# Loads, norms, experts and memory attention merged into fewer blocks

### What does this kernel compute?

```python
x = x + null_attention(layernorm(x), ctx, Wq, Wkv, null_kv, Wout, ln_scale, ln_bias)
#   16 heads over 64 context rows and one null row; its output is normed, scaled, shifted
x = x + block(layernorm(x), ...)      # causal attention, then 8 experts, top 2
#   h = relu(xe @ w1[e]);  y += gate[e] * (h @ w2[e])
x = x + memory_attention(ctx, layernorm(x), mask, b)
#   K, V = split(ctx); softmax(Q K^T / sqrt(32) + b + mask) V, 8 heads of 32
x = x + local_layers(layernorm(x), ...)   # 6 layers, the long part
```

### Which lines change?

The block of the first loads, the general norm function and the separate last norm are gone. The first block of null attention loads, norms x and projects K and V, each under its own semaphore. The hardware loops are unrolled, with the staging copies left out; the output's norm of batch b-1 runs within batch b. The experts are one block with weights split an expert ahead. Memory attention is one block over sixteen tiles with both norms, ordered by a table of times for each engine; the values carry a column of ones that gives the row sums, and mask and bias come in as a rank-1 product on TensorE. The diff, cut:

```diff
-        constants(nc, mem, w)                      # and setup_exponent, layer_norm, normalise
 # null_attention: first block
+                sp.dma_start(ident[:], w["ident"]).then_inc(ident_in, 16)
+                sp.dma_start(contexts[:], w["ctx"].rearrange("b m d -> m b d")).then_inc(ctx_in, 16)
+                sp.dma_start(wkv[:, :, 0:INNER], wkv_in[:, :, 0:INNER]).then_inc(k_in, 16)
+                sp.dma_start(x_all[:].rearrange("p b (t d) -> p b t d", t=T), w["x"].rearrange("b (t p) d -> p b t d", p=P)).then_inc(x_in, 16)
+                sp.dma_start(wkv[:, :, INNER:2 * INNER], wkv_in[:, :, INNER:2 * INNER]).then_inc(v_in, 16)
                 sp.dma_start(wq[:], w["Wq"].rearrange("(c p) n -> p c n", p=P)).then_inc(wload, 16)
...
             @block.tensor
             def _(pe):
-                pe.wait_ge(wload, 16 * 9)
+                pe.wait_ge(ident_in, 16)
+                pe.wait_ge(ctx_in, 16)
...
+                pe.wait_ge(k_in, 16)
...
+                pe.wait_ge(v_in, 16)
...
             @block.vector
             def _(dve):
-                dve.wait_ge(wload, 16 * 9)
-                for b in range(B):
-                    nc.vector.tensor_copy(vs[M:MN, b], null_v[M:MN, None, :].to_broadcast([1, HEADS, DH])).then_inc(setup, 1)
-                    nc.vector.tensor_copy(kTs[:, :, b, M:MN], null_k[:, None, :].to_broadcast([P, INNER // P, 1])).then_inc(setup, 1)
+                dve.wait_ge(x_in, 16)
+                for n in range(NT):
+                    nc.vector.bn_stats(stats[:, n], tile(x_all, n)).then_inc(stats_done, 1)
...
+                for n in range(NT):
+                    nc.vector.tensor_scalar(tile(xn, n), tile(x_all, n), mv[:, n, 0:1], rstd[:, n:n + 1], ALU.subtract, ALU.mult).then_inc(xn_done, 1)
                 for n in range(2 * B):
                     dve.wait_ge(v_full, n + 1)
                     nc.vector.tensor_copy(vs[0:M, n // 2, 8 * (n % 2):8 * (n % 2) + 8, :],
                                           bank[6 + n % 2][0:M, :].rearrange("p (h d) -> p h d", h=8)).then_inc(v_read, 1)
+                dve.wait_ge(wload, 16 * 7)
+                for b in range(B):
+                    nc.vector.tensor_copy(vs[M:MN, b], null_v[M:MN, None, :].to_broadcast([1, HEADS, DH])).then_inc(setup, 1)
+                    nc.vector.tensor_copy(kTs[:, :, b, M:MN], null_k[:, None, :].to_broadcast([P, INNER // P, 1])).then_inc(setup, 1)
 # null_attention: batches
+            if k == 2:
+                attention.append(("post", 0))
+            if k == 4:
+                attention.append(("scale", 0))
+        def sums_of(dve, b):
+            yb = y[:, b].rearrange("p (t d) -> p t d", t=T)
+            for t in range(T):
+                nc.vector.bn_stats(stats[:, t], yb[:, t]).then_inc(post_done, 1)
+            for t in range(T):
+                dve.wait_ge(post_done, t + 1)
+                nc.vector.bn_aggr(mv[:, t], stats[:, t]).then_inc(post_mv, 1)
+            dve.wait_ge(post_mv, T)
+            nc.vector.tensor_scalar(rstd[:, 0:T], mv[:, 0:T, 1], 1e-6, None, ALU.add).then_inc(post_var, 1)
+        def scale_of(dve, b):
+            yb = y[:, b].rearrange("p (t d) -> p t d", t=T)
+            dve.wait_ge(post_pow, 1)
+            for t in range(T):
+                nc.vector.tensor_scalar(yb[:, t], yb[:, t], mv[:, t, 0:1], rstd[:, t:t + 1], ALU.subtract, ALU.mult).then_inc(scaled, 1)
+        def add_of(engine, calls, b):      # * ln_scale, + ln_bias, + x_all: three tensor_tensor of 128x1024
...
-        with nc.Fori(0, B) as b:
+        for b in range(B):
+                @block.gpsimd
+                def _(pool):
+                    if b > 0:
+                        pool.wait_ge(post_var, 1)
+                        nc.gpsimd.tensor_tensor(rstd[:, 0:T], rstd[:, 0:T], half[:, 0:T], ALU.pow).then_inc(post_pow, 1)
+                        add_of(pool, nc.gpsimd, b - 1)
...
-                    nc.vector.tensor_copy(xn_b[:], xn[:, b]).then_inc(xin, 1)
-                    nc.vector.tensor_copy(kT[:], kTs[:, :, b]).then_inc(kv_in, 1)
-                    nc.vector.tensor_copy(v[:], vs[:, b]).then_inc(kv_in, 1)
...
-        normalise(nc, mem, y, y, 1e-6, True)
+                sums_of(dve, B - 1)        # and on GpSimd the power
+                scale_of(dve, B - 1)
+                add_of(dve, nc.vector, B - 1)
 # experts: w1, w2 of experts 0 and 1 loaded, those of expert 0 split ahead of gating; then one block
-        with nc.Fori(0, E // 2 - 1) as pair:
-            body(pair, False)
-        body(E // 2 - 1, True)
+        jobs = [(e, b) for e in range(E) for b in range(B)]
+        for m in range(len(jobs) + 1):
+            if m < len(jobs):
+                order += [("part", NF * m + f) for f in range(NF)]
+                if m % B == 1 and m // B < E - 1:
+                    order += [("split", 2 * (m // B + 1)), ("split", 2 * (m // B + 1) + 1)]
+            if m >= 1:
+                order += [("add", T * (m - 1) + t) for t in range(T)]
 # memory_attention: one block (its inputs are loaded during the experts)
+MEMORY_TIMES = {
+    "PE": {"xT": [-300, -270], "scores": [0, 250, 500, 750], "probT": [215, 465, 715, 965], "values": [320, 570, 820, 1070]},
+    "ACT": {"xn": [-380], "xT": [-290, -260], "exp": [130, 380, 630, 880], "probT": [240, 490, 740, 990], "out": [1420]},
+    "DVE": {"stats": [-560], "shift": [-480], "max": [60, 310, 560, 810], "values": [400, 650, 900, 1150], "stats2": [1250], "shift2": [1330]},
+    "POOL": {"pow": [-520], "add": [440, 690, 940, 1190], "pow2": [1290]},
+}
+        pe_order, act_order, dve_order, pool_order = (in_time(MEMORY_TIMES[engine], {}, 1000, B) for engine in ("PE", "ACT", "DVE", "POOL"))
+                    elif kind == "scores":       # TensorE
+                        pe.wait_ge(xt_read, DC * b + DC)
+                        if n > 0:
+                            pe.wait_ge(s_read, n)
+                        for r in range(R):
+                            nc.tensor.matmul(bank[r][:, 0:DC * M], ones[:], row[:, b].rearrange("p c m -> p (c m)"), start=True, stop=False, skip_group_check=True)
...
+                    elif kind == "probT":        # TensorE
+                        pe.wait_ge(exp_done, n + 1)
...
+                    elif kind == "max":          # VectorE
+                        nc.vector.tensor_reduce(s4, scores, AX, ALU.max).then_inc(s_max, 1)
+                        dve.wait_ge(s_max, n + 1)
+                        nc.vector.tensor_tensor(p4, scores, s4[:, :, :, None].to_broadcast([P, R, DC, M]), ALU.subtract).then_inc(s_read, 1)
+                    elif kind == "values":       # VectorE; GpSimd then adds o to x_all
+                        nc.vector.reciprocal(total[:, :, :, None], heads[:, :, :, MD:MV]).then_inc(o_recip, 1)
...
+                    elif kind == "stats2":       # VectorE, the norm ahead of the local layers
+                        dve.wait_ge(added, T * n + T)
+                        sums(n, 1, stats2_done, aggr2_done, var2_done)
-        layer_norm(nc, mem, w)
```

### What did one profiled run look like?

How to read it: one execution, slowest core, us unless ns; L and a number is a source line. 1 busy time by engine, 2 the same in 40 slices (tenths; PEclk the granted TensorE clock), 3 DMA queues, 4 the chain that set the end, 5 groups by cost and what they waited for, 6 DMA issues and landing times. The chain is left out here.

```text
span 4279.1 us, 88046 instructions
## 1 busy us (share of the span) xinstructions
PE 3824.9 (89%) x34412; PEld 3123.7 (73%) x34412; DVE 2650.7 (62%) x5056; ACT 2045.9 (48%) x3751; POOL 1877.1 (44%) x1647
## 2 busy tenths in 40 slices
PE   5885898299963799999999999999999999999996
PEld 2654454288852688888888888888888888788885
DVE  2536654644455676677667766767667766766663
ACT  0332455022211555556555655555556555655552
POOL 0000222000002665666665665656656656666561
PEclk9887787599975899999999999999999999999998
DMA  2000000000000200021002100111002100211001
GB/s 87 1 0 11 1 1 1 21 26 33 0 12 33 69 24 24 20 67 44 19 23 57 53 24 22 38 50 40 23 24 64 43 22 24 58 42 31 23 19 54
DMA packets 101724, 131.02 MB, mean 31 GB/s; under 512 B 28492, under 2 KB 73838, under 8 KB 100718
## 3 DMA queue, kind: packets, MB, share of 16 engines
q1 hardware_dynamic: 100830, 121.79, 10.3%
q10 hardware_dynamic: 528, 4.19, 0.2%
HBM read 63.76 MB, written 4.19 MB: 16 GB/s over the span
## 5 line engine op out<-in xcount | busy, mean ns | idle before, releaser
L1965 POOL TENSOR_TENSOR l_norm<-l_norm,l_minus_half 128x16 f32<-128x16 f32 x192 | 600.8, 3129 | 38.5 <-DVE l_norm L2014 27.1
L1746 PE MATMUL psum<-l_wq_hi,l_xT_hi 128*128 128x512 f32 x1152 | 509.8, 443 | 16.3 <-DVE l_xT_lo L1996 13.7
L1962 POOL TENSOR_TENSOR l_qr<-l_qr,l_rot 128x512 f32<-128x512 f32 x384 | 503.8, 1318 | 44.2 <-DVE l_qr L2005 23.1
L1956 POOL TENSOR_TENSOR l_rot<-l_raw,l_turn 128x256 f32<-128x256 f32 x384 | 286.0, 745 | 519.6 <-ACT l_raw L1887 494.4
L1748 PE MATMUL psum<-l_wq_hi,l_xT_lo 128*128 128x512 f32 x1152 | 457.8, 397 | 0.0
L1747 PE MATMUL psum<-l_wq_lo,l_xT_hi 128*128 128x512 f32 x1152 | 456.2, 396 | 0.0
L1910 ACT COPY l_probT<-psum 128x512 f32<-128x512 f32 x384 | 220.8, 589 | 437.1 <-PE psum L1789 437.0
L1886 ACT ACTIVATE l_sq<-psum 128x512 f32<-128x512 f32 x384 | 229.5, 598 | 300.8 <-PE psum L1748 288.4
L1819 PE MATMUL psum<-l_wo,l_oT 128*128 128x256 f32 x1536 | 347.1, 379 | 0.8 <-ACT l_oT L1915 0.8
L1838 PE MATMUL psum<-l_y_hi,l_w_hi 128*128 128x256 f32 x1056 | 316.7, 300 | 25.9 <-DVE l_h L2072 25.9
L1819 PEld LDWEIGHTS psum<-l_wo,l_oT 128*128 128x128 f32 x1536 | 291.3, 190 | 44.5 <-ACT l_oT L1915 1.0
(11 more groups left out here) (295 smaller groups left out, 9246.3 us busy)
## 6 DMA issues: line engine op xcount, KB each, us to landing
l_v_even<-l_v_odd SPq DMA_DIRECT2D x168, 264.0 KB, 3.7
l_stage<-L_ffn_Wqkv SPq DMA_DIRECT2D x72, 256.0 KB, 3.1
ex_w<-L_ffn_w SPq DMA_DIRECT2D x16, 512.0 KB, 5.0
l_wo<-L_ffn_Wo SPq DMA_DIRECT2D x6, 1024.0 KB, 5.3
l_xs<-x_all SPq DMA_DIRECT2D x96, 64.0 KB
l_xs<-x_all SPq DMA_DIRECT2D x96, 63.5 KB
xa_wkv<-L_xattn_Wkv ACTq DMA_DIRECT2D x1, 4096.0 KB
l_stage<-L_ffn_W SPq DMA_DIRECT2D x12, 341.0 KB, 4.2
```

Of the source, the lines that this page charges most:

```text
L1746: nc.tensor.matmul(dst, xT_tile(xT_hi, d, t), wq_hi[:, d, cut], start=(d == 0), stop=False)
L1956: nc.gpsimd.tensor_tensor(r3[:, :, 0:HALF], q3[:, :, HALF:DH], sn[:, :, 0:HALF].to_broadcast([P, 8, HALF]), ALU.mult)
L1962: nc.gpsimd.tensor_tensor(qr[:, n % 4], qr[:, n % 4], rot[:, n % 2], ALU.add).then_inc(add_done, 1)
L1965: nc.gpsimd.tensor_tensor(norm[:, n % 4], norm[:, n % 4], minus_half[:], ALU.pow).then_inc(pow_done, 1)
```

### How long did it take before?

| | |
|---|---|
| median of 3 runs | 4282.23 us (4275.98 to 4282.73) |
| profiled execution | 4280.85 us, span 4279.1 us, mean granted clock 0.931 |
| busy | TensorE 89%, VectorE 62%, ScalarE 48%, GpSimd 44% |

### Did it help?

The kernel now needs 2.2% less time.

The changed kernel takes 4187.49 us (4185.66 to 4190.5, 4 runs) against 4282.4 us before (4275.98 to 4282.73, 4 runs): ratio 0.9783, 95% interval 0.9766 to 0.9799, so about 95 us faster. The profiled execution took 4190.5 us, span 4188.8, mean granted clock 0.935 (before 0.931).

A forecast was written before the change was run, and what follows sets the result against it. Before the long last stage the kernel was taken as bound by order, not by an engine. Gains of 28 + 21 - 6 + 3 + 13 + 19 = 78 us of 4282 gave 4204 us, range 4175 to 4234.

The forecast's parts named there:

- The start: Before null attention's first batch: TensorE's early projections let that batch start at about 63 us, 28 us gained.
- The norm behind the batches: After null attention's four batches: three quarters of the output's norm move into the batches, so 21 us go behind them.
- the charge: Inside null attention's batches: 6 us added because the moved norm meets a VectorE that is nearly full.
- The staging copies: In null attention's batches: leaving the copies out gives back 3 us.
- The experts: Expert stage: TensorE waits 4.10 us at each of three pair boundaries; one block should save about 13 us.
- The restart: Experts, after each pair boundary: each restart of TensorE is slow; no separate size given, within the about 13 us saved.
- Memory attention: Memory attention and its norms, 142.70 us: tiles become a serial loop near 5.4 us, stage 124 us, 19 us gained.
- a batch change: In memory attention, between batch elements: some 6 us each for transposes and statistics.
- Fill and tail: The two ends of memory attention: fill 11 us and tail 9 us.
- The last stage: The long local layers at the end: untouched, should keep their time.
- The strongest way to the other side: Memory attention tiles cost 11 us, null batches slow by 10 us more: near 4304 us; chance of slower 0.02.

### Why was the prediction right, and which terms were mis-sized?

The prediction said 4204 us, 4175 to 4234, because the stages ahead of the local layers wait on their order and not on an engine, and the change takes these waits out. That is the main cause of the measured 95 us: TensorE stood idle for 454.2 us before and for 339.4 after. Of the 90.3 us between the two profiled executions the start gave 31.5, the norm behind the batches 21.2, the experts 17.7 and memory attention 20.9. For each of these four stages an edit that took back most or all of its change cost the kernel 16.8 to 27.7 us:

- **The start.** It was said that the first batch starts 28 us earlier because the projections of K and V run under the loads and the norm. It starts 31.5 us earlier. With TensorE alone held back until the loads and the norm are done, the batch started 23.3 us later and the kernel took 4214.3 instead of 4187.5 us. The other 8.2 us come with the merged loads; the estimate had the context and half of Wkv at 13 us, and they were in use at 11.6.
- **The norm behind the batches.** It was said that 21 us go at the end and 6 us come back inside the batches. The stretch behind them fell from 31.67 to 10.51 us. With the norm back behind the batches the kernel took 4204.3 us, 16.8 more, where the stretch alone grew by 21.1: the charge was right in kind. By these times it is some 4 us, by the batches in the profiles 4 to 12, so the 6 foreseen isn't shown to be wrong.
- **The staging copies.** This term was the most mis-sized: 3 us were given back for leaving out three copies a batch. With the norm behind, the batches without the copies and the hardware loop took 257.3 us against 271.6 before, 14.2 us. With the copies put back the kernel took 12.3 us more, 8.1 of them in the batches: some 3 us of wait, and 5.3 us of TensorE's busy time at a lower granted clock. That the longer wait ahead of a batch causes the lower clock is likely and not shown, and the remaining 6 us, the hardware loop by the code, aren't settled: the batches move by some 5 us between profiles without an edit. As a whole the batches got 2.8 us shorter where 3 us more were foreseen, which is 6 of the 17 us by which the forecast was too high.
- **The experts.** It was said that each of three boundaries costs TensorE's pause of 4.1 us, and 13 us in all. It was 17.7, and with the pairs put back the stage lost 18.0 us: 12.0 of pauses and 6.0 because the products after a pause ran slower (behind the first of them the granted clock was 0.60 for 3 us and 0.83 for the next 3). The restart was named in the prediction, and priced at almost nothing.
- **Memory attention.** It was said that a tile becomes a serial loop near 5.4 us, slower than 4.06, and that the stage still gains 19 us. It gained 20.9; with its old form the kernel took 4215.2 us. The loop is shown: without the rank-1 products a plain tile took 4.02 instead of 6.02 us. But the sum came out near by luck, by two errors that cancel. The products cost 2.0 us a tile and not 1.1, so sixteen tiles are 96 us and not 86; a batch change costs 1.0 us and not 6, because transposes and statistics of the next batch fit into waits of the loop (the first and last exponential stand 93.3 us apart, and fifteen plain tiles are 90.3). Fill and tail, foreseen at 20 us, came to 21.6. They are where the stage gained: the exponentials span 93.1 us before and 93.3 after, and the stretches ahead of them and behind them fell by 7.2 and 13.9 us.
- **What nobody touched.** The last stage kept its time, as was said (2905.1 and 2906.0 us). Causal attention did not: 377.6 us before, 380.7 after, and 378.0 to 385.1 in the six experiments, which all have the same instructions there. Memory attention, too, took 117.3 to 121.0 us in the four experiments that leave it alone.

The strongest way to the other side, a tile of 11 us, did not come; the longest one was 7.05. No single error carries the miss of 17 us: by the profiles the gains from the batches as a whole, experts, start and memory attention were set too low by 6, 5, 3.5 and 2 us, while causal attention cost 3 and the local layers 1 that nobody charged; the last 4 to 5 us lie between the profiled executions and the medians (90.3 against 94.9).

### What carries over to other kernels?

Price an idle gap of TensorE as the gap plus the slow products behind it: here three pauses of 4 us cost 18 us, and putting back three small copies a batch cost 8 us in the batches of one pair of profiles where their wait was 3. Before moving VectorE work to GpSimd, look at which VectorE operations beside it read two operands from SBUF: here they were the ones that stood still. And a stage may get faster while its inner loop gets slower, so sum fill, loop, batch change and tail separately, and check each term against the trace even when the total fits. Where stages move without an edit, as here by up to 7 us, take the size of an effect from several profiles, not from one pair.

### What did the hardware show that was not expected?

- While GpSimd ran an elementwise operation of 2.35 us on 128x1024, a VectorE product with both operands in SBUF took 2.42 us instead of 0.43; the VectorE subtraction of the same size that reads one operand from PSUM kept its 428 ns mean, and took 0.43 us beside GpSimd too. The Trainium skill's page "SBUF — State Buffer", section "Who interferes with whom", says that a VectorE instruction with two SBUF inputs contends with a GpSimd instruction that reads SBUF. The trace agrees, by 8.5 us over three batches.
- Such a 128x1024 operation takes 2.36 us on GpSimd and 1.22 on VectorE. The Trainium skill's "Trainium Architecture — The Big Picture", section "The five engines, in one table", calls GpSimd's elementwise work about twice as slow as VectorE's; the trace agrees, with a factor of 1.9.
- After waits of 1.5 us the eight transposes of a batch took 1.06 or 1.07 us every time; after 2.27 us they took 1.71, 1.09 and 1.84; after 2.7 to 2.9 us before the change 1.97, 1.09, 1.97 and 1.09. Over those of 1.06 to 1.09 us the granted clock was 1.00 (2.4 GHz), over those of 1.97 it was 0.50 (1.2 GHz), and over those of 1.71 and 1.84 us 0.59 and 0.55. The longest wait, 2.88 us, was followed by 1.09, so the length of the wait alone doesn't decide.
- Causal attention's time follows its granted clock without any edit. Its windows in three kernels, the changed one, the one with the norm behind, and the one with the old memory attention:

```profile
339.69:720.34 380.65, 331.62 (x2000) 190.30 (x2000) 197.21 (x384) 181.68 (x320) 89.48 (x173) 0.75 0.01 4
```

```profile
349.58:727.58 378.00, 328.40 (x2000) 188.59 (x2000) 196.59 (x383) 181.65 (x320) 89.56 (x173) 0.76 0.01 4
```

```profile
336.57:721.55 384.98, 336.30 (x2000) 193.72 (x2000) 196.79 (x384) 181.48 (x320) 89.28 (x173) 0.74 0.02 4
```

The same 2000 products are busy for 328.4 to 336.3 us at a clock of 0.76 to 0.74, and the stage moves with them. This is one reason why the whole times of single experiments miss the change of their stage by up to 7 us. The four batches do the same: batches two to four, with the moved norm in five profiles, took 65.0 to 65.1 us ten times, 66.7 to 66.8 twice and 68.8 to 68.9 three times.
